# Gamma and beta of the norm folded into W1, Wqkv and the qkv bias on the chip; new lags of the software pipeline, the eight gathers as eight places

## What was changed

Once, ahead of the pipeline, beta is spread over 80 columns, multiplied with Wqkv (four accumulating matmuls) and added to the qkv bias; then gamma is multiplied into W1 and Wqkv, in place, in eight VectorE operations. Beta gives every row of h the same addend, which the difference of two rows takes out again, so W1 needs gamma alone. In every image the four ScalarE operations `affine` become one copy of 128 x 320, `copy_turned`. GpSimd's eight gathers stand at eight places of its list. All five lists have a new order and new lags. Lines of context and up to twelve columns of indentation are left out.

```diff
...
         veps = sb("veps", [S, 2])
+        beta_rows = sb("beta_rows", [128, KD, S])
         rstd = sb("rstd", [S, 2])
...
         bn_ready = sem("bn_ready")
+        beta_ready, fold_psum, bqkv_ready, weights_scaled = [
+sem(k) for k in ("beta_ready", "fold_psum", "bqkv_ready", "weights_scaled")]
         enc_in = [sem("enc_in0"), sem("enc_in1")]
...
-    keys_out(lag=2)
-    store_h1(lag=4)
-    similarity_out(lag=2)
-    similarity_back(lag=2)
-    load_input(lag=-2)
+    keys_out(lag=1)
+    similarity_back(lag=1)
+    load_input(lag=-3)
+    store_h1(lag=3)
+    similarity_out(lag=0)
 schedule(sp, step)
...
                 pool.tensor_tensor(carry[:, :], ident[0:1, 0:1], ident[0:1, 0:1], ALU.mult)
-            for r in range(TOPK // 4 * part, TOPK // 4 * part + TOPK // 4):
+            for r in [part]:
                 pool.indirect_dma_start(picked[:, e, r, :], None, kv_d[e],
...
-    off_diagonal(lag=-1)
-    gather(0, lag=-1)
-    gather(1, lag=-1)
-    inverse_root(lag=-3)
-    gather(2, lag=-1)
-    gather(3, lag=-1)
+    gather(1, lag=2)
+    gather(2, lag=2)
+    gather(3, lag=2)
+    inverse_root(lag=0)
+    gather(4, lag=2)
+    gather(5, lag=2)
+    gather(6, lag=2)
+    gather(7, lag=2)
+    off_diagonal(lag=1)
+    gather(0, lag=1)
 schedule(pool, step)
...
+def beta_part():
+
+    pe.wait_ge(att_w_in, 16 * 6)
+    pe.wait_ge(beta_ready, 1)
+    for k in range(KD):
+        mm = pe.matmul(X[0:S, 0:3 * KQ], beta_rows[:, k, :], wqkv[:, k, :], start=(k == 0), stop=(k == KD - 1))
+    mm.then_inc(fold_psum, 1)
+
 def step(n, o):
+    if isinstance(n, int) and (n, o) == (-1, 0):
+        beta_part()
     def condition(lag):
...
     def turn_xn(lag):
...
         if present:
+            if isinstance(b, int) and b == 0:
+                pe.wait_ge(bqkv_ready, 1)
             pe.wait_ge(xn_done, b + 1)
...
             if isinstance(b, int) and b == 0:
-                pe.wait_ge(att_w_in, 16 * 6)
+                pe.wait_ge(weights_scaled, 2)
             pe.wait_ge(xnT_done, b + 1)
...
-    hidden(lag=0)
-    conv(0, lag=-2)
-    chunk(7, lag=1)
-    conv_cond(0, lag=-2)
-    qkv_product(lag=0)
-    chunk(0, lag=0)
-    third(1, lag=1)
-    conv(3, lag=-1)
-    chunk(1, lag=0)
-    conv_cond(3, lag=-1)
-    conv(1, lag=-2)
-    turn_ao(lag=2)
-    chunk(2, lag=0)
-    conv_cond(1, lag=-2)
-    out_product(lag=2)
-    chunk(3, lag=0)
-    tokens(lag=-1)
-    upsample(lag=-3)
-    chunk(4, lag=0)
-    chunk(5, lag=0)
-    condition(lag=-3)
-    conv(2, lag=-2)
-    turn_xn(lag=-1)
-    third(0, lag=0)
-    conv_cond(2, lag=-2)
-    chunk(6, lag=0)
+    conv_cond(2, lag=0)
+    chunk(6, lag=2)
+    hidden(lag=1)
+    conv(0, lag=-1)
+    chunk(7, lag=2)
+    third(0, lag=2)
+    conv_cond(0, lag=-1)
+    third(1, lag=2)
+    conv(3, lag=0)
+    chunk(0, lag=1)
+    conv_cond(3, lag=0)
+    chunk(1, lag=1)
+    qkv_product(lag=1)
+    conv(1, lag=-1)
+    turn_ao(lag=3)
+    conv_cond(1, lag=-1)
+    out_product(lag=3)
+    chunk(2, lag=1)
+    tokens(lag=0)
+    chunk(3, lag=1)
+    upsample(lag=-2)
+    condition(lag=-2)
+    chunk(4, lag=1)
+    conv(2, lag=-1)
+    turn_xn(lag=0)
+    chunk(5, lag=1)
 schedule(pe, step)
...
-    def affine(lag):
+    def copy_turned(lag):
         b, e, present = image(n, o, lag)
...
             act.wait_ge(xnT_psum, b + 1)
-            for k in range(KD):
-                ins = act.activation(xnT[:, k, :], X[:, S * k:S * k + S], ACT.Identity,
-                                     bias=beta[:, k:k + 1], scale=gamma[:, k:k + 1])
-            ins.then_inc(xnT_done, 1)
+            act.activation(xnT[:, :, :].rearrange("p k s -> p (k s)"), X[:, 0:KD * S], ACT.Copy
+                           ).then_inc(xnT_done, 1)
     def hidden_copy(lag):
...
-    relu(4, lag=0)
-    shifted_copy(2, lag=-2)
-    up_top(lag=-3)
-    absolute(lag=-3)
-    relu(5, lag=0)
-    pair_relu(6, lag=0)
-    affine(lag=-1)
-    up_bottom(lag=-3)
-    gate(2, lag=-2)
-    relu(6, lag=0)
-    pair_relu(7, lag=0)
-    hidden_copy(lag=-1)
-    spread(0, lag=-3)
-    spread(1, lag=-3)
-    top_copy(2, lag=-2)
-    pair_relu(0, lag=-1)
-    spread(2, lag=-3)
-    relu(7, lag=0)
-    gate(0, lag=-3)
-    exponent(lag=1)
-    shifted_copy(3, lag=-2)
-    pair_relu(1, lag=-1)
-    similarity(lag=0)
-    top_copy(0, lag=-3)
-    shifted_copy(1, lag=-3)
-    spread(3, lag=-3)
-    relu(0, lag=-1)
-    pair_relu(2, lag=-1)
-    gate(3, lag=-2)
-    pair_relu(3, lag=-1)
-    ao_copy(lag=1)
-    pair_relu(4, lag=-1)
-    relu(1, lag=-1)
-    gate(1, lag=-3)
-    pair_relu(5, lag=-1)
-    relu(2, lag=-1)
-    residual(lag=-1)
-    relu(3, lag=-1)
-    token_bias(lag=-2)
-    top_copy(1, lag=-3)
+    gate(0, lag=-1)
+    similarity(lag=2)
+    shifted_copy(3, lag=0)
+    pair_relu(1, lag=1)
+    spread(1, lag=-1)
+    exponent(lag=3)
+    relu(0, lag=1)
+    top_copy(0, lag=-1)
+    relu(1, lag=1)
+    pair_relu(2, lag=1)
+    shifted_copy(1, lag=-1)
+    gate(3, lag=0)
+    spread(2, lag=-1)
+    ao_copy(lag=3)
+    pair_relu(3, lag=1)
+    gate(1, lag=-1)
+    pair_relu(4, lag=1)
+    residual(lag=1)
+    relu(2, lag=1)
+    token_bias(lag=0)
+    pair_relu(5, lag=1)
+    top_copy(1, lag=-1)
+    relu(3, lag=1)
+    shifted_copy(2, lag=-1)
+    absolute(lag=-2)
+    pair_relu(6, lag=1)
+    relu(4, lag=1)
+    up_top(lag=-2)
+    copy_turned(lag=0)
+    spread(3, lag=-1)
+    up_bottom(lag=-2)
+    gate(2, lag=-1)
+    pair_relu(7, lag=1)
+    relu(5, lag=1)
+    hidden_copy(lag=0)
+    spread(0, lag=-2)
+    relu(6, lag=1)
+    relu(7, lag=1)
+    top_copy(2, lag=-1)
+    pair_relu(0, lag=0)
 schedule(act, step)
...
 dve.wait_ge(tok_w_in, 16 * 5)
+dve.tensor_copy(beta_rows[:, :, :], beta.unsqueeze(2).to_broadcast([128, KD, S])).then_inc(beta_ready, 1)
 dve.wait_ge(const_chain, 2)
...
+def fold_affine():
+
+    dve.wait_ge(fold_psum, 1)
+    dve.tensor_tensor(bqkv[:, :], X[0:S, 0:3 * KQ], bqkv[:, :], ALU.add).then_inc(bqkv_ready, 1)
+    for w in (w1, wqkv):
+        for k in range(KD):
+            ins = dve.tensor_scalar(w[:, k, :], w[:, k, :], gamma[:, k:k + 1], None, ALU.mult)
+        ins.then_inc(weights_scaled, 1)
+    dve.wait_ge(bqkv_ready, 1)
+
 def step(n, o):
+    if isinstance(n, int) and (n, o) == (-1, 0):
+        fold_affine()
     def reciprocal(half, lag):
...
     def qkv_bias(lag):
...
         if present:
-            if isinstance(b, int) and b == 0:
-                dve.wait_ge(att_w_in, 16 * 6)
             dve.wait_ge(qkv_psum, b + 1)
...
-    diff(3, lag=0)
+    prob_sum(lag=2)
+    value_product(lag=2)
+    prob_inverse(lag=2)
+    value_sum(lag=2)
+    qkv_bias(lag=0)
     normalise_ao(lag=2)
     diff(4, lag=0)
-    diff(5, lag=0)
     gated_product(3, lag=-1)
-    coefficients(lag=0)
+    top_eight(lag=1)
     residual_add(3, lag=-1)
-    top_eight(lag=1)
     add_residual(lag=2)
     gated_product(1, lag=-2)
+    diff(5, lag=0)
     residual_add(1, lag=-2)
+    moments(lag=-1)
     diff(6, lag=0)
-    moments(lag=-1)
     variance(lag=-1)
     diff(7, lag=0)
-    qkv_bias(lag=0)
     normalise(lag=-1)
...
     diff(0, lag=-1)
+    diff(1, lag=-1)
     key_product(lag=1)
+    diff(2, lag=-1)
     pair_sum(lag=1)
-    diff(1, lag=-1)
+    gated_product(0, lag=-3)
     maximum(lag=1)
+    coefficients(lag=-1)
     below_maximum(lag=1)
-    diff(2, lag=-1)
-    gated_product(0, lag=-3)
     residual_add(0, lag=-3)
-    prob_sum(lag=1)
-    value_product(lag=1)
-    value_sum(lag=1)
-    prob_inverse(lag=1)
+    diff(3, lag=-1)
 schedule(dve, step)
```

## What the kernel has to compute

```python
xn = (x - mu) * jax.lax.rsqrt(var + LN_EPS) * gamma + beta
h = jnp.einsum('bsd,fd->bsf', xn, W1)                       # f = 128
pair = jax.nn.relu(h[:, :, None, :] - h[:, None, :, :] + b1)
pair = jax.nn.relu(jnp.einsum('bijf,gf->bijg', pair, W2) + b2)
sim = jnp.einsum('bijg,og->bijo', pair, W3)[..., 0] + b3[0] # diagonal set to 0
_, top_idx = jax.lax.top_k(sim, k_sparse)                   # 8 of 80
...
qkv = jnp.einsum('bsd,ed->bse', xn, Wqkv) + bqkv            # e = 192
...                                                         # softmax over the 8, times v, times Wout
return x + out
```

## Baseline

| | us |
|---|---|
| time, median of 3 runs | 3231.14 |
| lowest, highest | 3230.07, 3232.8 |
| profiled execution, its own time | 3232.72 |
| its span | 3231.0 |
| PE busy over the span | 2960.9 (92%) |
| DVE busy | 2171.9 (67%) |
| ACT busy | 1969.9 (61%) |
| POOL busy | 870.2 (27%) |

### Its profile

The page is one execution under the profiler, slowest core; times in us unless marked ns, Lnnn a source line. Parts: engine busy times, 40 slices in busy tenths (PEclk is TensorE's granted clock), DMA queues, the critical chain, the costliest instruction groups (busy, mean ns, idle before and its releaser), DMA issues. The chain is left out here.

```text
span 3231.0 us, 43315 instructions
## 1 busy us (share of the span) xinstructions
PE 2960.9 (92%) x11988; PEld 1603.0 (50%) x11989; DVE 2171.9 (67%) x4040; ACT 1969.9 (61%) x3284; POOL 870.2 (27%) x1153
## 2 busy tenths in 40 slices
PE   6999998999998999999999757899999899999998
PEld 2333333333333333333333257655555688888886
DVE  5899998999998999998999655533322234333334
ACT  5999998999999999999999611033322111111111
POOL 0333333333333333333333321122222111211111
PEclk9999999999999999999999855699999999999999
DMA  4011111101111111011011043144333211321111
GB/s 143 25 31 30 30 28 31 29 27 29 31 30 28 31 30 30 27 30 30 28 31 31 29 157 115 39 134 130 127 108 103 88 66 71 116 74 65 65 66 53
DMA packets 115909, 190.95 MB, mean 59 GB/s; under 512 B 30970, under 2 KB 49611, under 8 KB 115340
## 3 DMA queue, kind: packets, MB, share of 16 engines
q1 hardware_dynamic: 86028, 125.18, 11.9%
q0 software_dynamic: 29824, 65.06, 6.5%
HBM read 119.90 MB, written 70.25 MB: 59 GB/s over the span
## 5 line engine op out<-in xcount | busy, mean ns | idle before, releaser
L301 POOL DMA_INDIRECT picked<-kv_d,idx x512 | 519.5, 1015 | 165.5 <-issue 165.5
L412 PE MATMUL Z<-pair,w 128*64 128x400 f32 x2048 | 462.2, 528 | 67.5 <-ACT r L572 55.0
L737 DVE TENSOR_TENSOR pair<-hT 128x800 f32<-128x800 f32 x512 | 494.2, 976 | 10.9 <-ACT hT L551 6.9
L355 PE MATMUL Y<-xs,conv_w 128*128 128x512 f32 x1024 | 495.2, 606 | 5.3 <-ACT xs L522 3.7
L565 ACT ACTIVATE pair<-pair,vectors 128x800 f32<-128x800 f32 x512 | 489.9, 957 | 9.1 <-DVE pair L737 2.6
L1593 ACT ACTIVATE region<-ffn_GU 128x512 f32<-128x512 f32 x80 | 47.9, 599 | 534.9 <-PE ffn_GU L1541 485.7
L572 ACT ACTIVATE r<-Z,vectors 128x400 f32<-128x400 f32 x512 | 299.9, 586 | 14.1 <-PE Z L412 7.8
L1628 DVE TENSOR_TENSOR ffn_hid_lo<-region,ffn_hid_hi 128x512 fp32r<-128x512 f32 x80 | 55.4, 692 | 373.8 <-ACT ffn_hid_hi L1603 373.8
L365 PE MATMUL Y<-xc,conv_w 128*128 128x512 f32 x512 | 293.8, 656 | 6.1 <-ACT xc L490 6.1
L412 PEld LDWEIGHTS Z<-pair,w 128*64 128x64 f32 x2048 | 107.7, 136 | 375.6 <-ACT pair L565 197.5
L290 POOL TENSOR_TENSOR sim<-sim_in,off_diag 80x80 f32<-80x80 f32 x64 | 37.9, 593 | 950.5 <-DMA sim_in<-sim_d 950.5
(11 more groups left out here) (191 smaller groups left out, 5072.3 us busy)
## 6 DMA issues: line engine op xcount, KB each, us to landing
y_d<-ffn_y SPq DMA_DIRECT2D x88, 256.0 KB, 2.4
sim_d<-sim_rows SPq DMA_DIRECT2D x64, 200.0 KB, 1.9
h_d<-h SPq DMA_DIRECT2D x64, 160.0 KB, 2.1
ffn_h_in<-h_d SPq DMA_DIRECT2D x40, 256.0 KB, 2.7
xn_d<-ffn_xn SPq DMA_DIRECT2D x40, 256.0 KB, 2.0
region<-xn_d SPq DMA_DIRECT2D x10, 1024.0 KB, 9.3
region<-h_d SPq DMA_DIRECT2D x10, 1024.0 KB, 11.3
out<-region SPq DMA_DIRECT2D x10, 1024.0 KB, 5.1
```

Source lines behind the costliest of these rows:

```text
L301: pool.indirect_dma_start(picked[:, e, r, :], None, kv_d[e], bass.IndirectOffsetOnAxis(idx[:, e, r:r + 1], 0)).then_inc(picked_in, 16)
L355: pe.matmul(Y[e][:, 0:D], conv_w[:, l, m, :], xs[:, e, 2 * m:2 * m + D], start=(m == 0), stop=False)
L412: mm = pe.matmul(Z[c % 2][PG * m:PG * m + PG, 0:CW], w2[:, :], pair[:, c, :, HALF * m:HALF * m + HALF], start=True, stop=True)
L737: dve.tensor_tensor(pair[:, c, :, :], hT[:, CH * c:CH * c + CH].unsqueeze(2).to_broadcast(shape), hT[:, :].unsqueeze(1).to_broadcast(shape ...
```

## Timing with the edit

| | before, us | after, us |
|---|---|---|
| median | 3230.61 | 3149.55 |
| lowest, highest | 3229.98, 3232.8 | 3145.98, 3150.38 |
| span of the profiled execution | 3231.0 | 3148.6 |

What follows compares the result with a forecast made beforehand. It took ScalarE to set the old pace narrowly and TensorE to be busiest after the change; 3231 - 48 (0.75 us per image) + 4 (folding at the start) = 3187 us, range 3150 to 3226 us.

Steps and rivals of the forecast that it cites:

- ScalarE sets the pace: In the old image loop, ScalarE is busiest, 26.5 of 28.1 us per image, narrowly ahead of TensorE's 26.0.
- TensorE becomes the busiest, and its packing decides: In the changed loop, ScalarE falls to 25.3 us per image; TensorE's 26.0 leads, and its packing decides the gain.
- the gain per image: In the pipeline over 64 images, 0.75 us less per image, 48 us in all.
- two shares of TensorE: TensorE busy 94.2% of the loop gives 27.6 us per image (31 us in all); 96% gives 27.1 (64 us).
- room of 1.17 us per image: In the loop, the most that can be gained per image by replacing four ScalarE operations with one copy.
- The term for ScalarE: Per image, ScalarE loses four operations of 417 ns, 1.67 us, and gets one copy of about 0.50 us.
- Single gathers hold GpSimd for less: On GpSimd, this and new lags shorten waits for the inverse root: 1.3 us at the norm, 2.0 at the transposing matmul.
- The start: Ahead of the pipeline, the folding waits for the attention weights before the first upsampling, costing 3 to 5 us once.
- The single copy: On ScalarE, the copy of 320 columns out of PSUM that replaces four operations takes about 0.50 us per image.
- The way to the other side: The new order puts an in-order wait into every image, adding 0.6 us each: 3273 us; chance of slower 0.10.

## Looking back

### Why the prediction had the direction right, and the mechanism and the size wrong

**The main cause.** The old loop of 28.0 us per image was held by a ring of waits, not by an engine's work: VectorE's list from the normalised rows to the top eight, then four gathers and the inverse root on GpSimd, then the normalised rows of a later image; a second road through ScalarE's similarity rows and their way through memory was within 0.33 us of it. The new lists put the top eight earlier in VectorE's list (20.6 us behind the normalised rows before, 18.6 after) and the similarity rows earlier in ScalarE's (7.2 us behind the softsign before, 4.4 after). In the old kernel, the top eight moved three places up and the similarity rows two places up took the time from 3229.2 to 3173.5 us with nothing folded, as much as the whole new order without the folding (3177.0 us); the similarity rows alone gave 5 us. The folding adds 27 us once the rings are shorter (3177.0 to 3149.6 us), and nothing in the old order (3230.4 against 3231.0 us), where ScalarE waits for the softsign behind the four operations. In the new order without it, ScalarE's four operations stand close ahead of an activation for which VectorE then waits 0.50 us per image, on its way from the normalised rows to the top eight; with the one copy it waits 0.07 us, and the image is 0.5 us shorter.

**"ScalarE sets the pace" was the step that failed.** The prediction read it from the highest busy time, 470.89 of 500 us. With the folding alone ScalarE had 0.85 us per image less to do (455.73 of 500 us), and the time did not move. The Trainium skill, Perfetto Trace Analysis, section Identifying the Most-Contended Engine, takes the engine of highest occupancy for the one to optimise first; in this loop that was ScalarE, and the measurement decides against it.

**"TensorE becomes the busiest, and its packing decides" was right of the rows and wrong of the limit.** TensorE is busy in 494 to 498 of 500 us in the changed kernel, but with a tap matmul of 0.94 us per image left out the time was 3148.9 us, and with a token product of 0.95 us added the image grew by 0.7 us only. TensorE was close to the limit, by about 0.25 us per image, and did not set it. Its busy time for the same work had grown from 25.8 to 26.5 us per image (means of two windows of 500 us in each kernel), so a share of 94% or 96% of the old busy time was no bound. The same page of the Trainium skill, in the note at its top, calls matmul busy time a bad metric for how close a kernel is to roofline, because matmuls are pipelined. The run with the matmul left out agrees: TensorE's busy time fell by 0.47 of the 0.94 us, and the time of the kernel by nothing.

**The term of the sum that was mis-sized** is the gain per image: 0.75 us forecast, 1.3 us measured (28.0 to 26.7), 79 us over the pipeline instead of 48. The 0.75 us was chosen between two shares of TensorE, with a shorter wait for the inverse root expected for a reason that did not hold, so the right direction owes something to luck: the folding, from which the prediction took its room of 1.17 us per image, gave nothing by itself. The range was built around the shares and ended at 3150 us. The term for ScalarE was misread as well: four operations of 417 ns were counted as 1.67 us per image, but they overlapped and kept ScalarE busy for 1.35 us (31.0 us for 23 images), so the relief was about 0.9 and not 1.17 us.

**"Single gathers hold GpSimd for less" was wrong.** GpSimd runs mask, four gathers, inverse root, four gathers in both kernels, with the same distances in images; the eight places only cut the same round at another point. The forecast that the wait for the inverse root would shrink came true (1.3 to 0.72 us per image), by VectorE's and ScalarE's lists. Freeing GpSimd for the root after two gathers instead of four made the old kernel 7 us slower; the scores then waited 1.4 us for the last gather, and the root itself took 1.41 us instead of 0.73.

**The start** was forecast at 3 to 5 us for the folding; the first copy of h comes 2.1 us later, at 61.6 us. But it came at 56.7 us with the folding alone and at 57.9 with the new lists alone, both ahead of the old kernel's 59.5, one profiled execution each, so no run shows that the folding costs anything there. The single copy was forecast at 0.50 us and took 0.42. What follows the last copy of h gave 5 us that the sum had not.

**The way to the other side**, an in-order wait put into every image, did not happen; such a wait was in the old loop already, and the change took part of it out.

**What stays open.** What holds the changed loop at 26.7 us was tested only for ScalarE's total work (1.0 to 1.2 us per image taken off: 3149.7 us) and TensorE's. The trace points to the same ring, VectorE without a gap from the normalised rows to the top eight. Leaving out the folding made this way 0.5 us longer and doubling the token product 0.6 us, and the image grew by 0.5 and 0.7 us, but no run shortened it there. In the old order the top eight was not moved without the similarity rows. Why the start is later with both halves of the change than with either, and what gave 5 us behind the last copy of h, stay open.

### What to carry to other kernels

Where several engines are each busy for 91 to 95% and every list repeats, look for a ring before counting work: start at a wait that returns every period, follow releasers and in-order predecessors until the same piece comes back, and see whether any piece on the way has time to spare; the sum from one turn to the next is the period in any case. Work beside the ring is worth nothing until the ring is shorter, and a second ring of nearly the same length hides the worth of opening the first, so shorten both before judging either. Test a limit by taking work off the engine, not by its busy share.

### What the runs showed of the hardware

GpSimd's small operations took longer in the changed kernel for the same shapes (medians, 500 to 1500 us): the mask 943 ns where it took 610, the inverse root 1037 where it took 733, the 1 x 1 operation ahead of the gathers 522 where it took 183. In one image of the changed kernel the mask starts at 934.18 us, during VectorE's difference of two SBUF inputs, which ends at 934.93, and the mask ends at 935.15. Over all images of the two kernels the mask took 343 to 349 ns in the five cases with no VectorE operation of two SBUF inputs beside it. In the other 123 it ended behind that operation, by 0.21 us in the median of either kernel. The Trainium skill, SBUF — State Buffer, section SBUF: two separate sides, has it that a VectorE operation with two SBUF inputs and a GpSimd operation that reads SBUF exclude one another for a whole instruction; these rows agree with that, and no run moved the one operation alone. The longer inverse root and 1 x 1 operation cost the ring that binds about 0.6 us per image of what the lists had gained; the mask lies on the way through the similarity rows, which had 0.4 us to spare.

The issue of a gather on GpSimd shows the same pattern. It took 907 ns undisturbed. Where it started during such a VectorE operation that had at least 0.3 us to go, it ended 0.78 us (median) behind the end of that operation: 66 gathers of the kernel before, 114 of the changed one, all between 0.775 and 0.792 us. The fourth gather, the last ahead of the inverse root, is one of these: 1.38 us in the old kernel, 1.31 in the changed one, and 1.65 with the similarity rows moved. In the last case the difference of two rows began 0.10 us before it and lasted until 947.99 us, and the gather ended at 948.76. So where such an operation begins changed what this gather cost the ring; no run moved one for that alone.
